# Normed sum in three parts, logits between high and low passes, two largest experts by the largest-eight instructions, last routing products on GpSimd

## The diff under test

x1 is formed in three parts (128, 128 and 256 columns) in place of two of 256, and each part has its own bank, its own transposes and its own copies. TensorE's first gate and up does all eight high products first, then the logits, then the four low ones. On ScalarE the high parts of x1 stand ahead of the full copies that the logits read, and the sum of the exponentials comes out of the exponential. On VectorE the two largest are found by a largest-eight instruction and one that gives their positions, all in one place ahead of the hidden rows of pair 0; the comparisons with the positions and the last products are on GpSimd, and the hidden rows of the first routed pair wait for them.

```diff
-        bank_x1 = [psX[:, 0:2 * P], psQ[:, 0:2 * P]]
+        bank_x1 = [psX[:, 0:P], psO[:, 0:P], psQ[:, 0:2 * P]]
...
+        X1_PARTS = [slice(0, 1), slice(1, 2), slice(2, 4)]
...
# GpSimd
-            for row in (X0, X1, A, R, Y):
+            for row in (X0, X1, A, R):
                 deviation(row)
+            pool.wait_ge(top_done, 2)
+            then(nc.gpsimd.tensor_copy(chosen_at[:], top_at[:, 0:2]))
+            pool.wait_ge(router_step, NE + 7)
+            for n, chosen in enumerate((first, second)):
+                then(nc.gpsimd.tensor_scalar(chosen[:], number[:], chosen_at[:, n:n + 1], tinv[:], ALU.is_equal, ALU.mult))
+            then(nc.gpsimd.tensor_tensor(first[:], first[:], second[:], ALU.add))
+            nc.gpsimd.tensor_tensor(comb[:], first[:], gate_p[:], ALU.mult).then_inc(comb_done, 1)
+            deviation(Y)
...
# TensorE
+            def first_gate_up_high():
+                for part, cs in enumerate(X1_PARTS):
+                    pe.wait_ge(xT_hi_done, 4 + part)
+                    for c in range(cs.start, cs.stop):
+                        hi, lo = weights(AT["gu", 0], slice(c * QUARTER, (c + 1) * QUARTER))
+                        nc.tensor.matmul(bank_gu[0], xT_hi[:, c, 0:OWN], hi, start=c == 0, stop=False)
+                        nc.tensor.matmul(bank_gu[0], xT_hi[:, c, 0:OWN], lo, start=False, stop=False)
+            def first_gate_up_low():
+                for part, cs in enumerate(X1_PARTS):
+                    pe.wait_ge(xT_lo_done, 4 + part)
+                    for c in range(cs.start, cs.stop):
+                        hi, _ = weights(AT["gu", 0], slice(c * QUARTER, (c + 1) * QUARTER))
+                        mm = nc.tensor.matmul(bank_gu[0], xT_lo[:, c, 0:OWN], hi, start=False, stop=c == CH - 1)
+                mm.then_inc(gu_mm, 1)
...
             turn_x1()
-            gate_up(0, (0, 1))
+            first_gate_up_high()
             logits()
-            gate_up(0, (2, 3))
+            first_gate_up_low()
...
# VectorE
-            for half in range(2):
-                at = slice(half * HID // 2, (half + 1) * HID // 2)
+            for cs in X1_PARTS:
+                at = slice(cs.start * P, cs.stop * P)
                 nc.vector.scalar_tensor_tensor(out=x1[:, at], in0=y_mid[:, at], scalar=rstd[:, A:A + 1],
                                                in1=x_in[0][:, at], op0=ALU.mult, op1=ALU.add).then_inc(x1_added, 1)
...
-            def route():
+            def shift_logits():
                 dve.wait_ge(router_mm, 1)
                 then(nc.vector.tensor_reduce(tmax[:], bank_logits, AX_X, ALU.max))
                 then(nc.vector.tensor_scalar(gate_p[:], bank_logits, tmax[:], None, ALU.subtract))
+            def find_top():
                 dve.wait_ge(router_exp, 1)
-                then(nc.vector.tensor_reduce(tsum[:], gate_p[:], AX_X, ALU.add))
                 then(nc.vector.reciprocal(tinv[:], tsum[:]))
                 then(nc.vector.tensor_scalar(gate_p[:], gate_p[:], tinv[:], None, ALU.mult))
-            def choose(best, chosen, among):
...
-            def combine():
...
+                nc.vector.max(highest[:], gate_p[:]).then_inc(top_done, 1)
+                dve.wait_ge(top_done, 1)
+                nc.vector.max_index(top_at[:], highest[:], gate_p[:]).then_inc(top_done, 1)
+                then(nc.vector.tensor_tensor(tsum[:], highest[:, 0:1], highest[:, 1:2], ALU.add))
                 then(nc.vector.reciprocal(tinv[:], tsum[:]))
                 then(nc.vector.tensor_tensor(tinv[:], tinv[:], rstd[:, R:R + 1], ALU.mult))
...
+                dve.wait_ge(comb_done, 1)
                 for j in range(2):
                     e = 2 * (u - N_SHARED_PAIRS) + j
...
-            route()
+            shift_logits()
             cut(1)
+            find_top()
             for u in range(PAIRS):
...
-                if u == 0:
-                    choose(top1, first, gate_p)
                 hidden_low(u)
-                if u == N_SHARED_PAIRS - 1:
-                    then(nc.vector.scalar_tensor_tensor(out=left[:], in0=first[:], scalar=-2.0, in1=gate_p[:],
-                                                        op0=ALU.mult, op1=ALU.add))
-                    choose(top2, second, left)
-                    combine()
+                if u == 1:
                     nc.vector.tensor_scalar(x1[:], x1[:], mean_var[:, X0, 0:1], None, ALU.add).then_inc(x1_shifted, 1)
-                    todo = ahead
                 cut(todo - ahead)
...
# ScalarE
+            x1_high(0)
+            x1_high(1)
+            x1_turned(0)
+            x1_high(2)
+            x1_turned(1)
+            x1_turned(2)
...
-            nc.scalar.activation(gate_p[:], gate_p[:], ACT.Exp, scale=rstd[:, R:R + 1]).then_inc(router_exp, 1)
+            nc.scalar.activation(gate_p[:], gate_p[:], ACT.Exp, scale=rstd[:, R:R + 1],
+                                 accum_out=tsum[:]).then_inc(router_exp, 1)
```

More of the change, by code:

```diff
@@ L166, in build_program @@
         w_g = sb("w_g", [P, CH, NE])
[L167 to L170, removed]
+        number = sb("number", [P, NE])
+        gate_p, first, second, comb = (sb(n, [P, NE]) for n in ("gate_p", "first", "second", "comb"))
+        highest, top_at, chosen_at = sb("highest", [P, 8]), sb("top_at", [P, 8], mybir.dt.uint32), sb("chosen_at", [P, 2])
         tmax, tsum, tinv = (sb(n, [P, 1]) for n in ("tmax", "tsum", "tinv"))
@@ L227, in build_program @@
         x1T_done, router_mm, router_exp, router_step = sem("x1T_done"), sem("router_mm"), sem("router_exp"), sem("router_step")
+        top_done, route_step, comb_done = sem("top_done"), sem("route_step"), sem("comb_done")
         gu_mm, silu_done, hid_done = sem("gu_mm"), sem("silu_done"), sem("hid_done")
@@ L317, in deviation, with then @@
                                         ALU.pow).then_inc(rstd_done, 1)
-            for row in (X0, X1, A, R, Y):
+            for row in (X0, X1, A, R):
                 deviation(row)
+            n_route = [0]
+            def then(ins):
+                n_route[0] += 1
+                ins.then_inc(route_step, 1)
+                pool.wait_ge(route_step, n_route[0])
+            pool.wait_ge(top_done, 2)
[6 more added lines that the diff above has]
+            deviation(Y)
         @block.tensor
@@ L551, in turn_x1 @@
             def turn_x1():
[L553 to L564, removed]
+                for part, cs in enumerate(X1_PARTS):
+                    pe.wait_ge(x1_added, part + 1)
+                    for c in range(cs.start, cs.stop):
+                        at = (c - cs.start) * P
+                        mm = nc.tensor.transpose(bank_x1[part][:, at:at + P], x1[:, c * P:(c + 1) * P], ident[:])
+                    mm.then_inc(turn_mm, 1)
@@ L565, in gate_up @@
+            def first_gate_up_low():
+                for part, cs in enumerate(X1_PARTS):
+                    pe.wait_ge(xT_lo_done, 4 + part)
+                    for c in range(cs.start, cs.stop):
+                        hi, _ = weights(AT["gu", 0], slice(c * QUARTER, (c + 1) * QUARTER))
+                        mm = nc.tensor.matmul(bank_gu[0], xT_lo[:, c, 0:OWN], hi, start=False, stop=c == CH - 1)
+                mm.then_inc(gu_mm, 1)
+            def gate_up(u):
                 if u >= 2:
@@ L566, in gate_up @@
                     pe.wait_ge(hid_done, u - 1)
[L567 to L572, removed]
+                for c in range(CH):
+                    term = (xT_hi[:, c, 0:OWN], xT_lo[:, c, 0:OWN],
+                            weights(AT["gu", u], slice(c * QUARTER, (c + 1) * QUARTER)))
+                    mm = three_each(bank_gu[u % 2], [term], (xT_lo_done, 6), c == 0, c == CH - 1)
@@ L574, in logits @@
+                mm.then_inc(gu_mm, 1)
             def logits():
-                pe.wait_ge(x1T_done, 2)
+                pe.wait_ge(x1T_done, 3)
                 pe.wait_ge(gate_landed, 16)
@@ L605, in _ @@
             turn_x1()
-            gate_up(0, (0, 1))
+            first_gate_up_high()
             logits()
-            gate_up(0, (2, 3))
+            first_gate_up_low()
             for u in range(PAIRS):
                 if u + 1 < PAIRS:
-                    gate_up(u + 1, range(CH))
+                    gate_up(u + 1)
                 turn_hidden(u)
@@ L706, in _ @@
             for e in range(NE):
-                nc.vector.memset(rank[:, e:e + 1], float(NE - e)).then_inc(router_step, 1)
+                nc.vector.memset(number[:, e:e + 1], float(e)).then_inc(router_step, 1)
             dve.wait_ge(x_landed[0], 16)
@@ L769, in _ @@
             dve.wait_ge(rstd_done, A + 1)
-            for half in range(2):
-                at = slice(half * HID // 2, (half + 1) * HID // 2)
+            for cs in X1_PARTS:
+                at = slice(cs.start * P, cs.stop * P)
                 nc.vector.scalar_tensor_tensor(out=x1[:, at], in0=y_mid[:, at], scalar=rstd[:, A:A + 1],
```

(30 more changed lines are left out.)

## The program it belongs to

```python
x = x + _layernorm(attn(_layernorm(x)))          # 32 heads, latent keys and values, causal
x = x + _layernorm(moe(_layernorm(x)))

def moe(x2):                                     # 16 experts, 2 chosen for each token, and a shared one
    g_s, u_s = jnp.split(x2 @ shared_w_gate_up.T, 2, axis=-1)
    shared_out = silu(g_s) * u_s @ shared_w_down.T
    probs = softmax(x2 @ gate_w.T)
    topk_vals, topk_idx = top_k(probs, 2)
    topk_vals = topk_vals / sum(topk_vals)
    combine = sum(one_hot(topk_idx, 16) * topk_vals[..., None], axis=1)
    g, u = jnp.split(einsum('th,eih->eti', x2, w_gate_up), 2, axis=-1)
    out_e = einsum('eti,ehi->eth', silu(g) * u, w_down)
    return einsum('eth,te->th', out_e, combine) + shared_out
```

## Where the time went without the edit

| what | value |
| --- | --- |
| time, median of 3 runs (lowest to highest) | 158.59 us (158.15 to 158.63) |
| the profiled execution: its time, its span | 158.38 us, 156.6 us |
| TensorE matmul busy over the span | 149.3 us (95%) |
| VectorE, ScalarE, GpSimd busy | 136.9 us (87%), 114.7 us (73%), 3.6 us (2%) |
| granted TensorE clock, 100 us to the end | 1.00 |
| TensorE busy in 110 to 150 us | 5.00 us in each 5 us |
| VectorE busy in 120 to 135 us | 5.00 us in each 5 us |
| start to start of two 512-column products in a full stream | 0.23 to 0.24 us |
| the chain of waits from 105 to 152 us | TensorE, but for 0.39 us of ScalarE at 105.55 |
| eight logits products in the chain | 107.68 us, 0.80 us long |
| one GpSimd power on 128x1 | 0.55 us |

### One profiled run, no edit

How to read it: one execution, slowest core, us unless ns; L and a number is a source line. 1 busy time by engine, 2 the same in 40 slices (tenths; PEclk the granted TensorE clock), 3 DMA queues, 4 the chain that set the end, 5 groups by cost and what they waited for, 6 DMA issues and landing times.

```text
span 156.6 us, 2601 instructions; the slowest of 8 cores (156.1 to 156.6 us)
## 1 busy us (share of the span) xinstructions
PE 149.3 (95%) x882; PEld 129.6 (83%) x882; DVE 136.9 (87%) x323; ACT 114.7 (73%) x213; POOL 3.6 (2%) x12
## 2 busy tenths in 40 slices
PE   6989999999999999999999999999999999999980
PEld 6989999898987888888888888687887888888870
DVE  1857568799999999999999998998999999999864
ACT  3155677898999999899797966944764798777600
POOL 1300000000000000000000000011000000000001
PEclk9999999999999999999999999999999999999999
DMA  4899999999999999867480826352385899970001
GB/s 136 122 379 333 315 337 350 337 339 345 326 341 349 331 354 326 272 228 262 142 314 15 309 85 264 136 178 96 134 294 164 317 236 294 310 266 4 0 0 67
DMA packets 6636, 36.83 MB, mean 235 GB/s; under 512 B 864, under 2 KB 1248, under 8 KB 3040
## 3 DMA queue, kind: packets, MB, share of 16 engines
q1 hardware_dynamic: 6480, 36.54, 70.1%
q10 hardware_dynamic: 144, 0.13, 0.2%
HBM read 36.41 MB, written 0.26 MB: 234 GB/s over the span
## 4 chain that ended last, share of the span: by engine, by line
PE 87%; DMA 5%; ACT 2%; DVE 2%; issue 1%; SPq 1%; DVEq 0%; ACTq 0%
PE psS L332 6%; PE psS L336 6%; PE psS L333 6%; DMA raw<-w_lat 5%; PE psQ L333 5%; PE psQ L336 5%; PE psQ L332 5%; PE psS L456 4%; PE psW L332 4%; PE psW L336 4%; PE psW L333 4%; PE psS L455 2%; PE psQ L369 2%; PE psX L369 2%; PE psX L394 2%; PE psO L491 2%
## 5 line engine op out<-in xcount | busy, mean ns | idle before, releaser
L626 DVE TENSOR_TENSOR cut_lo<-raw,cut_hi 128x1024 fp32r<-128x1024 f32 (+2 forms) x68 | 76.7, 1157 | 3.0 <-ACT cut_hi L880 2.8
L880 ACT ACTIVATE cut_hi<-raw 128x1024 fp32r<-128x1024 f32 (+2 forms) x68 | 65.4, 1005 | 1.9 <-DMA raw<-w_lat 1.5
L332 PE MATMUL psS<-cut_hi,xT_hi 128*128 128x512 f32 x40 | 16.1, 402 | 0.1
L333 PE MATMUL psS<-cut_lo,xT_hi 128*128 128x512 f32 x40 | 15.8, 395 | 0.0
L336 PE MATMUL psS<-cut_hi,xT_lo 128*128 128x512 f32 x40 | 15.5, 396 | 0.0
L947 ACT ACTIVATE probs<-probs,nmax 128x128 f32<-128x128 f32 (+1 forms) x32 | 14.2, 447 | 1.0 <-DVE nmax L692 1.0
L332 PE MATMUL psW<-cut_hi,o_hi 128*128 128x512 f32 x32 | 13.3, 414 | 0.3 <-ACT o_hi L880 0.3
L333 PE MATMUL psW<-cut_lo,o_hi 128*128 128x512 f32 x32 | 12.6, 394 | 0.0
L348 PE MATMUL psX<-ident 128*128 128x128 f32 x66 | 10.3, 326 | 1.6 <-POOL ident L310 1.6
L348 PEld LDWEIGHTS psX<-ident 128*128 128x128 f32 x66 | 9.9, 238 | 1.6 <-POOL ident L310 1.6
L880 ACT ACTIVATE hid_hi<-psT 128x256 fp32r<-128x256 f32 x10 | 3.8, 384 | 9.7 <-PE psT L586 9.7
(11 more groups left out here) (185 smaller groups left out, 330.8 us busy)
## 6 DMA issues: line engine op xcount, KB each, us to landing
raw<-w_gu SPq DMA_DIRECT2D x10, 1024.0 KB, 6.4
raw<-w_q SPq DMA_DIRECT2D x8, 1024.0 KB, 15.0
raw<-w_o SPq DMA_DIRECT2D x8, 1024.0 KB, 11.8
raw<-w_dn SPq DMA_DIRECT2D x10, 512.0 KB, 4.7
raw<-w_lat SPq DMA_DIRECT2D x2, 512.0 KB, 8.5
raw<-w_k SPq DMA_DIRECT2D x1, 1024.0 KB, 13.6
raw<-w_v SPq DMA_DIRECT2D x1, 1024.0 KB, 18.1
x_own<-x SPq DMA_DIRECT2D x1, 256.0 KB, 2.9
```

The lines of the kernel that those rows point to most:

```text
L332: nc.tensor.matmul(dst, hi_l, hi_r, start=start and n == 0, stop=False)
L333: nc.tensor.matmul(dst, hi_l, lo_r, start=False, stop=False)
L626: nc.vector.tensor_tensor(cut_piece(cut_lo, piece), raw_piece(piece), fp(cut_piece(cut_hi, piece)), ALU.subtract).then_inc(cut_done, 1)
L880: return nc.scalar.activation(dst, src, ACT.Copy)
```

## A guess before measuring

TensorE was taken to set the time, so only gaps in its stream could be won: 0.2 + 0.1 + 0.2 - 0.1 = 0.4 us, giving 158.2 us, 8 times in 10 between 157.7 and 158.7.

## Timing with the edit

Run time stayed within half a per cent, down by 0.47%.

The changed kernel takes 157.78 us (median of 14 runs, 157.55 to 158.28), the kernel before 158.50 us in the same comparison (median of 14 runs, 158.15 to 160.38). The ratio is 0.9953, 95% interval 0.9937 to 0.9969: 0.5% faster, 0.72 us.

The account below looks back on a forecast made before the run.

Parts of the forecast that it names:

- TensorE sets the time, only gaps can be won: From 105 us on: TensorE is busy in every slice with almost the same work after, so only idle gaps count.
- The first gate product 0.2 us earlier: At the normed sum: a 128-column first copy lets the product start at about 105.75, not 105.98; 0.2 us won.
- with all the high products ahead of the logits a bubble goes too: First gate and up: the bubble before the low products goes; 0.1 us more won.
- the 0.3 us booked for the start: At the normed sum: 0.2 us for the earlier first gate product and 0.1 us for the bubble before the low products.
- The waits at pairs 1 and 2 worth 0.2 us together: Hidden-row transposes: fewer small VectorE instructions free the second wait surely, the first perhaps; 0.2 us won together.
- the 0.15 us for each: Transposes of pairs 1 and 2: each wait for VectorE's hidden rows really costs about 0.15 us, though 0.40 us idle shows.
- 0.1 us off for the new work ahead of pair 0: Pair 0: hidden rows behind the cut and find_top end at 112.45, just when TensorE comes; 0.1 us taken off.
- GpSimd done near 115 us, before it is asked: Routing: GpSimd's five operations, 0.55 us each, end near 115 us, before the first routed pair asks for them.

Follow-up runs that it names:

- the kernel before, packed: Kernel before with its three one-column tiles in one tile, so tiles behind lie 64 bytes lower, no instruction changed: 158.43 us, ratio 0.9997.

## Afterwards

### Why the prediction was right in kind and too small in size

The kernel went from 158.50 to 157.78 us, 0.72 us or 0.5% faster; forecast was 158.2 us, a gain of 0.4 us that most likely would stay within 0.3%. The direction held and the time lies in the range, near its lower end (157.7). Steps below are counted in the trace from the idle products ahead of the normed sum to TensorE's end: 49.46 us before, 48.71 us after, 0.75 us won (medians of eight cores).

**Main cause.** Before the change, TensorE waited at the transposes of pairs 1 and 2 for hidden rows that VectorE delivered late, because the search for the largest and second largest probability stood just ahead of them. The largest-eight instructions, placed ahead of pair 0, took that work out of the way, and a cut of weights now fills the 0.44 us in which VectorE had waited for the exponential: from the largest logit to the hidden rows of pair 1 VectorE took 6.64 us before and 6.02 us after. How much of that is the filled wait and how much the shorter search was not tried apart. With the routing changed alone, the kernel took 158.10 us and was 0.35 us ahead by the transposes of pair 3; with the whole change it was 0.55 us ahead there. With four small unused VectorE operations, 1.04 us together, put back at pair 0 of the changed kernel, the load ahead of pair 1's transposes stood idle 1.27 us and the kernel took 158.98 us, slower than before the change (0.2 us of that comes from tile addresses, see the last step). Five small operations put at pair 1, where the changed VectorE has slack, in place of the five on GpSimd cost nothing (157.95 us).

**TensorE sets the time, only gaps can be won: right.** 882 products before and after, 95% busy both times.

**The first gate product 0.2 us earlier: right in size.** It came 0.19 us earlier, since ScalarE's copy of 128 columns ends before the last transposes start. What the forecast did not see is that this gain depends on the other half of the change. The step "with all the high products ahead of the logits a bubble goes too", taken as 0.1 us, was worth about 0.05 us, but it also put the logits 0.2 us later, and VectorE's chain starts from them. With the three parts and the high products first alone, the kernel took 158.86 us (ratio 1.0025, interval 1.0012 to 1.0039): it lost 0.23 us. The forecast added the terms as if each stood by itself. They do not: by the transposes of pair 3 they are worth -0.23 and +0.35 us alone, together +0.55 us. The late logits explain the loss: from VectorE's first routing instruction to the transposes of pair 1 it took 7.17 us before and 7.18 us with the three parts alone, in every core to 0.02 us, and VectorE had stood idle for the logits for 0.24 us ahead of that. With the logits put back behind six products they came just as late (they then waited for VectorE's low parts), the 7.18 us were the same, and the stretch was 49.65 us in place of 49.46; the kernel's time of 158.50 us (ratio 1.0008, interval 0.9996 to 1.0019) is too coarse to show it. That the sum of the terms comes near the measured gain owes something to luck: the 0.3 us booked for the start are a loss of 0.23 us alone, and a gain of 0.20 us (the new wait at pair 0 inside) only because the routing was changed with it.

**The waits at pairs 1 and 2 worth 0.2 us together: too small.** From the transposes of pair 0 to those of pair 3 the kernel took 12.25 us before and 11.94 us after, 0.31 us less, and that with the new wait at pair 0 inside. Both waits are won, the first one too, of which the forecast was not sure and counted about a third: its load still stands idle for 0.19 us, but the product behind the transposes follows after 0.14 us, as where nothing waits. And the 0.15 us for each was read from the start of the transposes alone: where transposes had waited, the product behind them started 0.19 us after them in place of 0.14 us, so each wait took about 0.05 us more.

**0.1 us off for the new work ahead of pair 0: about right.** The hidden rows of pair 0 start 0.55 us later than before, TensorE's load waits 0.28 us for them, and the gate product behind those transposes starts 0.20 us after them in place of 0.14 us. Against the kernel with the three parts alone, which has no such wait, that is 0.07 us.

**GpSimd done near 115 us, before it is asked: right, the number partly by luck.** It ended at 115.14, but not with five operations of 0.55 us: three took 0.2 to 0.4 us and two 1.2 us. It was not needed either, as the kernel with these operations on VectorE shows.

**What no term held: 0.23 us from the addresses.** The new routing tiles moved all tiles of the second half 64 bytes lower, and in the last two pairs TensorE's 256-column products then start 0.114 us apart in six cores and 0.118 us in two, in place of 0.119 us in all eight. With a filler tile that moves them back and no instruction changed, the changed kernel's stretch is 48.94 us. So 0.52 us of the 0.75 come from the instructions, where 0.4 was forecast, and 0.23 us from the layout. Moved the same way, the kernel before won only 0.11 us. In the kernel's time this part cannot be told from nothing: with the filler 157.90 us and ratio 0.9959 (0.9945 to 0.9973) against 0.9953 (0.9937 to 0.9969).

### What to carry to other kernels

Small instructions on a helper engine cost by where they stand: find the point at which the busy engine meets the helper's chain, and move the work to a place where the helper waits anyway or has slack. An earlier start on the busy engine is worth nothing, or less, while it only leads to a later meeting with that chain; so test both halves of such a change alone before adding their gains. When the trace shows a gain where nothing was changed, look at what moved in memory, and compare with a filler tile before giving the credit to the idea.

### What the runs showed of the hardware

The pace of 256-column products goes with tile addresses. With the second half's tiles at the old place (five kernels) TensorE takes 4.87 to 4.88 us from the transposes of pair 8 to the end; 64 bytes lower (four kernels, the changed one among them) 4.76 to 4.81 us, and 96 bytes higher 4.81 us (medians of eight cores, one trace of each kernel). The 512-column products, whose stationary operand did not move, start 0.233 us apart everywhere. Not all cores take the finer pace: over the last two pairs of the changed kernel six cores space these products 0.114 us apart and two 0.118 us; in the kernel before, packed, three and five. At the old place all eight cores have 0.119 us in all five kernels. Which tile matters, and why, was not tried.

Two of GpSimd's five operations took 1.2 us on 128x16 where the others took 0.2 to 0.4 us. The timeline of the changed kernel, core 3, GpSimd beside VectorE:

```profile
111.85 0.44 POOL L336 TENSOR_SCALAR first<-number,chosen_at,tinv 128x16 f32<-128x16 f32 x1 [0.39 <-DVE tinv L832]
...
112.09 1.22 DVE L659 TENSOR_TENSOR cut_lo<-raw,cut_hi 128x1024 fp32r<-128x1024 f32 x1
...
112.39 1.21 POOL L336 TENSOR_SCALAR second<-number,chosen_at,tinv 128x16 f32<-128x16 f32 x1
...
113.56 1.21 DVE L659 TENSOR_TENSOR cut_lo<-raw,cut_hi 128x1024 fp32r<-128x1024 f32 x1
...
113.69 1.16 POOL L337 TENSOR_TENSOR first<-first,second 128x16 f32<-128x16 f32 x1
...
114.92 0.22 POOL L338 TENSOR_TENSOR comb<-first,gate_p 128x16 f32<-128x16 f32 x1
```

The two long ones begin inside a VectorE cut and end 0.29 and 0.08 us behind it; the one that begins between cuts takes 0.22 us, and in the kernel with four small VectorE operations at that place the sum took 0.22 us as well. In the kernel with the routing alone the last product began inside a cut and took 1.18 us, where it takes 0.22 us here. VectorE's cuts are no longer for it, 1.21 to 1.22 us. The Trainium skill, page "SBUF — State Buffer", section "Who interferes with whom", says that a VectorE instruction with two SBUF inputs contends with a GpSimd instruction that reads SBUF; the trace agrees, with 1.2 us for an operation that takes 0.44 us when it begins ahead of the cut. Here it cost nothing, as 1.8 us were left until the hidden rows of pair 2.
